# Loading and preparing the weights layer by layer in the first periods, and leaving out the product that counts neighbours

**Profiler page.** How to read it: one execution, slowest core, us unless ns; L and a number is a source line. 1 busy time by engine, 2 the same in 40 slices (tenths; PEclk the granted TensorE clock), 3 DMA queues, 4 the chain that set the end, 5 groups by cost and what they waited for, 6 DMA issues and landing times.

```text
span 1162.5 us, 25961 instructions
## 1 busy us (share of the span) xinstructions
PE 1100.3 (95%) x8602; PEld 527.8 (45%) x8602; DVE 1061.9 (91%) x2433; ACT 1046.2 (90%) x2809; POOL 1000.7 (86%) x834
## 2 busy tenths in 40 slices
PE   2689999999999999999999999999999999999795
PEld 1434444444444444444444444444444444443253
DVE  3389999999999999999999999999999999998486
ACT  1389999999999999999999999999999999999598
POOL 0199999999999999999999999999999999999565
PEclk9999999999999999999999999999999999999897
DMA  1000000000000000000000000000000000000013
GB/s 39 12 10 11 6 11 11 11 11 6 11 10 11 10 6 10 12 10 10 5 11 11 10 10 6 10 11 10 11 6 11 11 11 8 2 2 1 1 47 100
DMA packets 29808, 14.87 MB, mean 13 GB/s; under 512 B 3927, under 2 KB 29676, under 8 KB 29676
## 3 DMA queue, kind: packets, MB, share of 16 engines
q1 hardware_dynamic: 29676, 13.20, 3.9%
HBM read 9.00 MB, written 4.19 MB: 11 GB/s over the span
## 4 chain that ended last, share of the span: by engine, by line
PE 87%; ACT 4%; issue 1%; DVE 1%; POOL 1%; ACTq 0%; POOLq 0%; DVEq 0%
PE bank L992 40%; PE bank L1003 10%; PE bank L1106 6%; PE bank L1019 6%; PE bank L1006 2%; PE bank L1056 2%; PE bank L1087 2%; PE bank L1115 2%; PE bank L1068 2%; ACT Z L423 1%; PE bank L1080 1%; PE bank L1096 1%; PE bank L1070 1%; PE bank L1069 1%; PE bank L1072 1%
## 5 line engine op out<-in xcount | busy, mean ns | idle before, releaser
L1595 POOL TENSOR_TENSOR Z<-gl,gx 128x896 f32<-128x896 f32 x512 | 848.3, 1683 | 67.9 <-ACT gl L1240 55.9
L1417 DVE TENSOR_TENSOR Z<-bank,gx 128x1024 f32<-128x1024 f32 x512 | 598.2, 1210 | 0.4 <-ACT gl L1240 0.4
L992 PE MATMUL bank<-Z,ssum 128*32 128x512 f32 x4096 | 518.6, 601 | 3.7 <-issue 3.1
L1182 ACT ACTIVATE Z<-Z 128x896 f32<-128x896 f32 x512 | 506.9, 990 | 3.6 <-POOL Z L1595 3.5
L1180 ACT ACTIVATE Z<-gl,gr 128x128 f32<-128x128 f32 x512 | 227.0, 443 | 0.0
L992 PEld LDWEIGHTS bank<-Z,ssum 128*32 128x32 f32 x4096 | 103.5, 111 | 140.9 <-issue 113.1
L1191 ACT ACTIVATE prob<-bank,negmax 128x128 f32<-128x128 f32 x512 | 148.9, 400 | 0.0
L1003 PE MATMUL bank<-gl,slin 128*128 128x512 f32 x256 | 137.9, 620 | 0.0
L1426 DVE TENSOR_REDUCE negmax<-bank 128x4 f32<-128x512 f32 x128 | 87.2, 681 | 7.7 <-PE bank L1006 7.7
L1200 ACT ACTIVATE pT<-bank 128x512 f32<-128x512 f32 x128 | 83.7, 654 | 2.9 <-PE bank L1019 2.9
L1019 PE MATMUL bank<-ident,prob 128*128 128x128 f32 x512 | 80.7, 280 | 1.8 <-ACT prob L1191 1.7
(11 more groups left out here) (187 smaller groups left out, 1683.1 us busy)
## 6 DMA issues: line engine op xcount, KB each, us to landing
xin<-x_dram SPq DMA_DIRECT2D x64, 64.0 KB, 2.0
adj_a<-adj_dram SPq DMA_DIRECT2D x64, 64.0 KB, 1.8
out_dram<-Z SPq DMA_DIRECT2D x16, 256.0 KB, 2.3
vec<-L_gnn_w_attn_dram SPq DMA_DIRECT2D x8, 0.1 KB
ident<-ident_dram SPq DMA_DIRECT2D x1, 64.0 KB
w0x<-L_gnn_W_dram SPq DMA_DIRECT2D x1, 64.0 KB
w1x<-L_gnn_W_dram SPq DMA_DIRECT2D x1, 64.0 KB
raw<-L_gnn_W_l_dram SPq DMA_DIRECT2D x1, 64.0 KB
```

The costliest lines, as they stand in the source:

```text
L992: last = mm(E[half][32 * c:32 * c + 32, :], ssum[:, t, :], Z[:, half, t, c::4, :], start=(t == 0), stop=False, skip_group_check=True)
L1182: A(Z[:, half, t, last:TILES, :], Z[:, half, t, last:TILES, :], ACT.Relu).then_inc(s_za, 1)
L1417: V.tensor_tensor(Z[:, half, t, 0:count, :], bcast(GL[g.slot2][:, 0:N].rearrange("p (a j) -> p a j", a=1), [F, count, N]), bcast(minus_gr, ...
L1595: G.tensor_tensor(Z[:, half, t, first:TILES, :], bcast(gl[:, g.slot2:g.slot2 + 1, :], [F, TILES - first, N]), bcast(minus_gr, [F, TILES - ...
```

**Old kernel.**

| | before |
|---|---|
| median of 3 runs | 1163.26 us (1163.24 to 1164.57) |
| the profiled execution: its time | 1164.27 us |
| the profiled execution: its span | 1162.5 us |
| granted TensorE clock, share of full speed | 0.99 |
| busy: TensorE (PE) | 1100.3 us, 95% |
| busy: VectorE (DVE) | 1061.9 us, 91% |
| busy: ScalarE (ACT) | 1046.2 us, 90% |
| busy: GpSimd (POOL) | 1000.7 us, 86% |

**Computes.**

```python
# x, adj: (64, 128, 128); adj holds 0 and 1
x = _layernorm(x + _L0_gnn_ref(x, adj, W, a))          # h = x @ W; tanh(s1_i + s2_j), masked softmax, attn @ h
x = _layernorm(x + _L1_gnn_ref(x, adj, W, a))          # leaky_relu(s_i + s_j), softmax @ h, plus adj @ h
x = _layernorm(x + _L2_gnn_ref(x, adj, W_l, W_r, w_attn))   # 8 heads: leaky_relu(g_r[i] + g_l[j]) . w_attn per pair i, j
x = _layernorm(x + _L3_gnn_ref(x, adj, widths, offsets, w_in2f, fw1, fb1, fw2, fb2, ow1, ob1, ow2, ob2))

# in layer 0:
su = jnp.sum(att_mat, axis=1)[:, :, None]
return jnp.where(su == 0, node_embedding, last_h)

# in layer 3, radial filters on d_ij = adj:
f_ij = jnp.exp(coeff * diff * diff)
W = ssp(f_ij @ fw1 + fb1) @ fw2 + fb2
W = W * rcut[..., None]
agg = jnp.einsum('bjf,bijf->bif', y, W)
out = ssp(agg @ ow1 + ob1) @ ow2 + ob2
```

**Modification.** The weights are loaded in four groups, one for each layer, each with a semaphore of its own; the groups of layers 1 to 3 are issued after the inputs of the graphs 0, 1 and 2. What prepares them moves from ahead of the loop into calls in the periods 0 to 3, with PSUM bank T as their workspace, and the first users wait for what they need. ScalarE's table for the filter's logarithm is loaded in period 2, between the two loads of the other table. In `attend0` the product of the adjacency with a column of ones goes; the reciprocal then covers one column.

```diff
-        weights = [(ident[:, :], ident_in), (heads[:, :], heads_in), (w0x[:, 0:F], W0), (w1x[:, 0:F], W1),
...
+        weights0 = [(ident[:, :], ident_in), (w0x[:, 0:F], W0),
...
+        weights1 = [(w1x[:, 0:F], W1),
...
+        weights2 = [(vec[FH * h:FH * (h + 1), 7:8], w_attn.rearrange("(f k) -> f k", k=1)) for h in range(H)]
+        weights2 += [(raw[:, 0, :], W_l), (raw[:, 1, :], W_r), (heads[:, :], heads_in)]
+        weights3 = [(radial[:, 0:1], widths.rearrange("(f k) -> f k", k=1)),
...
+                    (w2f[:, :], fw2), (win[:, :], w_in2f), (ow1s[:, :], ow1)]
...
-            for to, source in weights:
-                sp.dma_start(to, source).then_inc(s_w, 16)
...
+                if u == 0:
+                    load(weights1, s_w1)
+                if u == 1:
+                    load(weights2, s_w2)
+                if u == 2:
+                    load(weights3, s_w3)
+
+            load(weights0, s_w0)
+            for k in range(4):
+                sp.sem_inc(s_store[k], 16)
             in_main_loop(period)
...
-            pe.wait_ge(s_w, 16 * LOADS)
...
+            def turn_weights0():
+                pe.wait_ge(s_w0, 16 * len(weights0))
+                nc.tensor.transpose(T[:, 0:F], w0x[:, 0:F], ident[:, :]).then_inc(s_wT, 1)
+
+            def columns0(u):
+                if u != 0:
+                    return
+                pe.wait_ge(s_wTC, 1)
+                mm(T[:, 256:258], raw[:, 2, :], vec[:, 0:2], start=True, stop=True).then_inc(s_wa, 1)
+
+            def turn_weights1(u):
+                if u != 0:
+                    return
+                pe.wait_ge(s_w1, 16 * len(weights1))
+                pe.wait_ge(s_ws0, 1)
+                nc.tensor.transpose(T[:, 0:F], w1x[:, 0:F], ident[:, :]).then_inc(s_wT, 1)
+
+            def columns1(u):
+                if u != 0:
+                    return
+                pe.wait_ge(s_wTC, 2)
+                mm(T[:, 256:258], raw[:, 3, :], vec[:, 2:4], start=True, stop=True).then_inc(s_wa, 1)
+
+            def turn_weights2(u):
+                if u != 1:
+                    return
+                pe.wait_ge(s_ws1, 1)
+                pe.wait_ge(s_scl, 1)
+                nc.tensor.transpose(T[:, 0:F], raw[:, 4, :], ident[:, :])
+                nc.tensor.transpose(T[:, F:2 * F], raw[:, 5, :], ident[:, :])
+                nc.tensor.transpose(T[:, 2 * F:3 * F], raw[:, 1, :], ident[:, :]).then_inc(s_wlr, 1)
+
+            def filter_hidden(u):
+                if u != 2:
+                    return
+                pe.wait_ge(s_ws2, 1)
+                pe.wait_ge(s_w3, 16 * len(weights3))
+                pe.wait_ge(s_rad, 1)
+                pe.wait_ge(s_ones, 1)
+                mm(T[:, 0:2], w1f[:, :], radial[:, 6:8], start=True, stop=True)
+                mm(T[0:1, F:2 * F], ones[:, 0:1], ow2s[:, :], start=True, stop=True).then_inc(s_hid, 1)
+
+            def output_row(u):
+                if u != 2:
+                    return
+                pe.wait_ge(s_row, 1)
+                mm(T[:, 0:F], spread[:, :], ow2s[:, :], start=True, stop=False)
+                mm(T[:, 0:F], ones[0:1, :], brow[0:1, 0, :], start=False, stop=True).then_inc(s_row, 1)
+
+            def filter_values(u):
+                if u != 3:
+                    return
+                pe.wait_ge(s_row, 3)
+                pe.wait_ge(s_ssp, 1)
+                mm(T[:, 2:4], w2f[:, :], filt[:, 6:8], start=True, stop=True)
+                nc.tensor.transpose(T[:, F:2 * F], win[:, :], ident[:, :]).then_inc(s_fil, 1)
+
+            def out1_matrices(u):
+                if u != 3:
+                    return
+                pe.wait_ge(s_winC, 1)
+                mm(T[:, 0:F], winT[:, 0, :], ow1s[:, :], start=True, stop=True)
+                mm(T[:, F:2 * F], winT[:, 1, :], ow1s[:, :], start=True, stop=True).then_inc(s_out1, 1)
...
+                if g.offset == 0:
+                    pe.wait_ge(s_out1C, 1)
...
-                mm(X0[:, 0:F + 1], prob0[:, a.slot2, :], h0[:, a.slot2, 0:F + 1], start=True, stop=True)
-                mm(X0[:, F + 1:F + 2], adj_a[:, a.offset % ADJ_RING, :], ones[:, 0:1], start=True, stop=True)\
+                mm(X0[:, 0:F + 1], prob0[:, a.slot2, :], h0[:, a.slot2, 0:F + 1], start=True, stop=True)\
                     .then_inc(s_at0, 1)
...
                 finish_scores(at(u, 4), 0)
                 turn12(u)
                 near3(at(u, 7))
+                columns0(u)
                 project0(at(u, 0))
+                turn_weights1(u)
+                columns1(u)
+                filter_values(u)
                 project12(u)
                 attend2(at(u, 5))
                 pair_sums(u, 0)
...
                 attend1(at(u, 1))
+                turn_weights2(u)
+                filter_hidden(u)
+                output_row(u)
+                out1_matrices(u)
                 turn0(at(u, -1))
                 pair_sums(u, 5)
                 pair_sums(u, 6)
 
+            turn_weights0()
             in_main_loop(period)
...
+            def filter_radial(u):
+                if u != 2:
+                    return
+                act.wait_ge(s_rade, 1)
+                A(radial[:, 6:8], radial[:, 4:6], ACT.Exp).then_inc(s_rad, 1)
+
+            def filter_softplus(u):
+                if u != 2:
+                    return
+                act.wait_ge(s_hidb, 1)
+                nc.scalar.preload_act_table_set("natural_log_exp_and_others")
+                A(filt[:, 2:4], filt[:, 0:2], ACT.Abs).then_inc(s_soft, 1)
+                act.wait_ge(s_soft, 1)
+                A(filt[:, 2:4], filt[:, 2:4], ACT.Exp, scale=-1.0).then_inc(s_soft, 1)
+                act.wait_ge(s_soft, 2)
+                A(filt[:, 4:6], filt[:, 2:4], ACT.Ln, bias=1.0).then_inc(s_soft, 1)
+                nc.scalar.preload_act_table_set("exp_and_others")
...
                 tiles(u, 6)
+                filter_radial(u)
                 copy_nbr1(at(u, 1))
+                filter_softplus(u)
                 exps(at(u, 4), 1)
...
+            def weights0_ready():
+                dve.wait_ge(s_wT, 1)
+                V.tensor_copy(raw[:, 2, :], T[:, 0:F]).then_inc(s_wTC, 1)
+                dve.wait_ge(s_wa, 1)
+                V.tensor_copy(wcol[:, 0:2], T[:, 256:258]).then_inc(s_own, 1)
+                dve.wait_ge(s_own, 1)
+                V.tensor_copy(w0x[:, F:F + 1], wcol[:, 1:2])
+                V.tensor_copy(src0[:, :], bcast(wcol[:, 0:1], [F, N])).then_inc(s_ws0, 1)
+
+            def weights1_ready(u):
+                if u != 0:
+                    return
+                dve.wait_ge(s_wT, 2)
+                V.tensor_copy(raw[:, 3, :], T[:, 0:F]).then_inc(s_wTC, 1)
+                dve.wait_ge(s_wa, 2)
+                V.tensor_copy(wcol[:, 2:4], T[:, 256:258]).then_inc(s_own, 1)
+                dve.wait_ge(s_own, 2)
+                V.tensor_scalar(w1x[:, F:F + 1], wcol[:, 2:3], SLOPE - 1.0, None, ALU.mult)
+                V.tensor_scalar(w1x[:, F + 1:F + 2], wcol[:, 3:4], 1.0 - SLOPE, None, ALU.mult)
+                V.tensor_scalar(dst1[:, :], bcast(wcol[:, 3:4], [F, N]), 1.0 - SLOPE, None, ALU.mult)\
+                    .then_inc(s_ws1, 1)
+
+            def weights2_scaled(u):
+                if u != 0:
+                    return
+                dve.wait_ge(s_w2, 16 * len(weights2))
...
+                V.tensor_scalar(raw[:, 4, :], raw[:, 0, :], sgn[:, 3:4], None, ALU.mult)
+                V.tensor_scalar(raw[:, 5, :], raw[:, 1, :], sgn[:, 3:4], None, ALU.mult).then_inc(s_scl, 1)
+                V.tensor_scalar(sgn8[:, :], heads[:, :], sgn[:, 2:3], None, ALU.mult).then_inc(s_own, 1)
+                dve.wait_ge(s_own, 6)
+                dve.wait_ge(s_ones, 2)
+                for t in range(4):
+                    V.tensor_copy(ssum[:, t, t * H:(t + 1) * H], sgn8[:, :])
+
+            def weights2_ready(u):
+                if u != 1:
+                    return
+                dve.wait_ge(s_wlr, 1)
+                V.tensor_copy(wlT[:, :], T[:, 0:F])
+                V.tensor_scalar(wrT[:, :], T[:, F:2 * F], -1.0, None, ALU.mult)
+                V.tensor_copy(wrnT[:, :], T[:, 2 * F:3 * F]).then_inc(s_ws2, 1)
+
+            def score_matrices(u):
+                if u != 1:
+                    return
+                for m in range(16):
+                    V.tensor_scalar(slin[:, m, :], sgn8[:, :], SLOPE / (1.0 - SLOPE), None, ALU.mult)
+                for half in range(2):
+                    for q in range(4):
+                        picked = ident[:, :].rearrange("p (a t q c k) -> p c t a q k", a=2, t=4, c=4, k=1)[:, :, :, half, q]
+                        V.tensor_copy(rows[:, half * 4 + q, :, :].rearrange("p (c t) h -> p c t h", c=4),
+                                      bcast(picked, [N, 4, 4, H]))
+
+            def filter_exponents(u):
+                if u != 1:
+                    return
+                dve.wait_ge(s_w3, 16 * len(weights3))
...
```

(148 more changed lines are left out.)

66 lines of the change are left out of this document (1 added, 65 removed).

**After the run.** The edit saved 0.99% of the run time.

The kernel after takes 1152.12 us (median of 4 runs, 1151.33 to 1153.38) against 1163.58 us before (4 runs): a ratio of 0.9901, 95% interval 0.9884 to 0.9918, 11.5 us less. That is faster, as forecast, but by about half of the 21.5 us, and just above the range of 1134 to 1151 us.

The account below looks back on a forecast made before the run. The prediction took TensorE, busy 968.92 of 970 us, to bound the steady periods until VectorE takes over. From 1163.3 us it took 10.5 for the start and 11 for the steady periods: 1141.8, forecast 1142, range 1134 to 1151 us.

Parts of the forecast that it names:

- The start: Ahead of the first item: it begins some 22.5 us earlier, near 12 handed back in periods 0 to 3, about 10.5 kept.
- scaling layer 2's weights: Prepared work now in line between the first periods: hands back about 1.7 us of the head start.
- the score matrices with their copies: Prepared work between the first periods: matrices of 1.26 and 1.17 us, with copies about 4 us handed back.
- the filter with its two table loads: Filter's chain in period 2: about 4 us handed back, crossing three engines and loading a table twice at 1.28 us.
- the filter values and output matrices in period 3: Period 3, where TensorE waits for VectorE behind its tiles: about 2 us of the head start handed back.
- The steady periods: Counting product in attend0 leaves busy TensorE: 0.21 us for each of 64 items, 13.4 us, counted as 11 us.
- until VectorE took over: Steady periods: TensorE's savings leave the time until VectorE, busy 942.23 us with 27.8 us idle, becomes the limit.
- The rival that was named: TensorE loses the head start in periods 2 and 3, VectorE-ScalarE loop paces steady periods: near 1167 us; slower, chance 0.04.

**Why the prediction was half right.**

**The main cause.** The change made the kernel 11.5 us faster, and nearly all of that is the earlier start: with the counting product put back and the new start kept, the kernel still took 1152.9 us, against 1152.12 us without the product (the two ranges overlap) and 1163.58 us before. Leaving out the product gave 0.02 us a period at most, because a loop through ScalarE and TensorE, which does not hold the product, sets the period of 16.09 us.

**The start: right.** The forecast was that the first item begins some 22.5 us earlier, that about 12 us of it is handed back to the prepared work between the first periods, and that 10.5 us stay. The first item began 23.8 us earlier, and from item 8 on the lead was 10.75 us. The terms were near as well: by VectorE's check of the adjacency, the lead fell from 23.5 us at item 0 to 22.2 at item 1 (scaling layer 2's weights; forecast 1.7 us, measured 1.3), to 18.8 at item 2 (the score matrices with their copies; forecast 4, measured 3.4) and to 15.1 at item 3 (the filter with its two table loads; forecast 4, measured 3.7). The last term, the filter values and output matrices in period 3, seems too small: 2 us was forecast, and from 15.1 to 10.75 is 4.4 us. But some 3 us of that is TensorE's clock, which rose late in this execution (see the last section): in a run with the same start and an earlier rise the lead goes from 15.0 to 13.6 us. That the lead came out at the forecast 10.5 us is in part luck.

**The steady periods: the step that failed.** The prediction said that TensorE is busy 968.92 of 970 us, "so what leaves it leaves the time", and counted 0.21 us for each of 64 items, cut to 11 us in all. The prediction let this hold until VectorE took over. The period fell from 16.109 to 16.090 us, 1.2 us over 64 items, and even that is not shown to be the product's: the 23 instructions of ScalarE in a period that read PSUM took some 0.8 ns less each in this execution, which makes the same 0.02 us, and kernels with and without the product were seen with either time. Two things were wrong in that step.

First the size: the time from the layer 0 attention product to the next pair sums fell by 0.12 us, not 0.21, since part of what looked like the counting product's slot falls to whichever product is last there. That alone would have left 7.7 us.

Second, and larger, what leaves TensorE did not leave the time, because a loop through ScalarE was as long as TensorE's own work and took over at once, not VectorE and not later. ScalarE runs without a wait from its copy of the transposed x1 and x2 to its last tile of the period, 13.4 us; TensorE then sums that tile, finishes the scores and makes the next transposes, 2.7 us; and ScalarE waits for these. 13.4 + 2.7 us is the period. The counting product stood outside that stretch, where TensorE's time only turns into a wait ahead of the last pair sums: 0.60 us from the transposes of the probabilities ahead of them became 0.70 us. In the two periods ahead of layer 3's first neighbour sum, in which ScalarE has one copy less to make, the product's time was in the period: 16.09 us with it and 15.98 without. The runs show the same by place rather than by amount: the product cost 0.8 us in the kernel's time at its old place (no more than the runs of one kernel differ), but 14.8 us (1166.88 against 1152.12 us) between the scores and the transposes. One more copy of 0.16 us on ScalarE cost 12.2 us, although TensorE's work was the same. And calling the transposes ahead of the scores, with no work taken away, took the period to 15.995 us and the time to 1144.27 us.

**The rival that was named.** The prediction's way to the other side had steady periods "paced by the loop over VectorE and ScalarE, whose waits then grow by as much as TensorE saves". That is what TensorE's wait did, but through a loop of ScalarE and TensorE. The prediction priced it together with a lost head start, as a loss, and not by itself as the reason for a gain of half the size; taken alone it gives 1163.3 - 10.5 = 1152.8 us. VectorE, which the prediction had next in line, was not it: with 0.07 us more work for VectorE in each period the kernel took 1153.06 us (1151.73 to 1153.89), within the spread of the kernel after, and the period was 0.02 us longer, which is again the size of ScalarE's longer instructions.

**How the profile misled.** A matmul's end is modelled, so a short wait of TensorE lies under the tail of the matmul ahead of it, and the share of the chain of waits that TensorE has even rose, from 87% to 90%. The Trainium skill warns of this: "Trainium Kernel Development and Optimization", section Performance Expectations, calls matmul busy time a bad metric for how close a kernel is to roofline (the bound that the engines' peak rates set), because matmuls are pipelined. The traces agree in so far as TensorE read 99.6% busy over 960 us while it waited 0.1 us more in each period than before. What showed the loop was ScalarE's row with a wait of 0.65 us for the transposes, in both kernels.

**What to carry to other kernels.**

Before a cut on the busiest engine is priced, follow one period around: list each engine's gaps, see who ends them, and find the cycle whose pieces add up to the period; only work on that cycle is worth its duration, and the same instruction can be nearly free in one place and cost 14 us in another. Then find the next longest cycle: what a cut can win ends where the two are level, here at once. Before a difference of 0.02 us in a period is put down to an edit, see whether it stands in one wait or is spread over all instructions of an engine. Price a removed instruction by the distance between its neighbours with and without it, not by its own slot. Preparation that runs ahead of a pipeline can be moved into the pipeline's filling periods, but here about half of the head start was handed back, because the filling periods are a chain in which every added step counts.

**What the runs showed of the hardware.**

ScalarE's times for the same instructions come in two sizes by execution: the four exponentials of layer 2's scores that follow each other and read PSUM start 250.2 ns apart in five of the seven traces and 249.3 ns in the two others, throughout each trace. Over a period of 16.1 us this makes 0.02 us, over this kernel 1.2 us. Why is not known.

By the durations of its matmuls TensorE ran at the lower of its two clock levels (1.2 GHz) through the start, where it ran short groups of matmuls with waits of up to 4 us between them: a 128x128 transpose took 0.42 us there, and 0.27 us in the steady periods. When it rose differed between executions, and this moves the start by some 3 us. In the kernel after, 24 matmuls of the pair sums from 53.47 us on ran at the lower level; in the run with VectorE's operation doubled, whose start is the same but for that, they did not. The timeline of TensorE in that run:

```profile
52.86 2.78 PE L1038 MATMUL bank<-Z,ssum 128*32 128x512 f32 x24
```

They took 2.78 us there and 5.04 us in the kernel after, and the lead over the kernel before at item 8 was 13.6 us (150.09 to 136.52) instead of 10.75. So part of period 3's term above is the clock's, and differences of 1 to 3 us between single executions of these kernels say nothing about the edits; the periods do, down to the 0.02 us that ScalarE's two sizes make. The granted clock's column does not show this: it reads 1.00 in the first 29 us before, where the transposes took 0.42 us.
